# Bias of the first attention as three bfloat16 rows, and the second router's logits moved into the stage before

**Profile.** How to read it: one execution, slowest core, us unless ns; L and a number is a source line. 1 busy time by engine, 2 the same in 40 slices (tenths; PEclk the granted TensorE clock), 3 DMA queues, 4 the chain that set the end, 5 groups by cost and what they waited for, 6 DMA issues and landing times. The chain is left out here.

```text
span 1671.5 us, 36037 instructions
## 1 busy us (share of the span) xinstructions
PE 1448.9 (87%) x13060; PEld 883.3 (53%) x13060; DVE 1121.1 (67%) x2654; ACT 702.0 (42%) x949; POOL 414.5 (25%) x717
## 2 busy tenths in 40 slices
PE   6895999999999788499999989999967864697797
PEld 4553666666666444134434334434327762696697
DVE  5996555555556698687868768778637755464467
ACT  2211233333223255436656556566644423425214
POOL 1332000000000254413222222322323441608302
PEclk9997999999999899679999999999989986898799
DMA  5000000000000154411201211120012226221203
GB/s 169 1 1 1 0 1 0 0 0 0 0 0 0 47 169 150 98 31 26 35 22 21 37 26 21 22 39 2 3 57 95 95 66 163 56 55 41 52 4 54
DMA packets 91543, 69.35 MB, mean 41 GB/s; under 512 B 49781, under 2 KB 72054, under 8 KB 91126
## 3 DMA queue, kind: packets, MB, share of 16 engines
q1 hardware_dynamic: 90662, 66.94, 16.1%
q10 hardware_dynamic: 720, 0.26, 0.1%
HBM read 43.66 MB, written 23.13 MB: 40 GB/s over the span
## 5 line engine op out<-in xcount | busy, mean ns | idle before, releaser
L1267 DVE TENSOR_REDUCE MP<-PS 128x1 f32<-128x512 f32 (+3 forms) x768 | 382.9, 551 | 103.5 <-PE PS L1408 64.4
L1384 ACT ACTIVATE PT<-PS 128x1024 f32<-128x1024 f32 (+3 forms) x384 | 290.1, 811 | 161.2 <-PE PS L1454 160.5
L1404 PE MATMUL PS<-KS,QS 96*128 96x512 bf16 (+3 forms) x768 | 240.1, 346 | 28.4 <-DMA KS<-qk_parts 21.3
L1454 PE MATMUL PS<-QS,KS 99*128 99x512 bf16 (+3 forms) x768 | 189.7, 331 | 14.6 <-issue 7.8
L1352 POOL TENSOR_SCALAR_AFFINE_SELECT PT<-PT 128x256 f32<-128x256 f32 x256 | 102.0, 407 | 369.0 <-ACT PT L1384 367.3
L716 ACT ACTIVATE SG<-PS 128x1024 f32<-128x1024 f32 x72 | 73.7, 1023 | 259.6 <-PE PS L759 259.5
L1404 PEld LDWEIGHTS PS<-KS,QS 96*128 96x128 bf16 x768 | 71.1, 98 | 203.6 <-DVE MP L1267 112.4
L664 DVE TENSOR_TENSOR HH<-PS,SG 128x1024 f32<-128x1024 f32 x72 | 88.1, 1224 | 132.8 <-PE PS L765 132.7
L1431 PE MATMUL PS<-PT,VG 128*32 128x512 f32 (+3 forms) x1536 | 163.7, 498 | 5.9 <-POOL PT L1352 5.5
L748 PEld LDWEIGHTS PS<-WD,HH 128*128 128x128 f32 x1152 | 138.7, 192 | 30.6 <-issue 30.6
L748 PE MATMUL PS<-WD,HH 128*128 128x128 f32 x1152 | 138.9, 275 | 0.0
(11 more groups left out here) (308 smaller groups left out, 2403.6 us busy)
## 6 DMA issues: line engine op xcount, KB each, us to landing
future_v<-VF SPq DMA_DIRECT2D x8, 1024.0 KB, 4.3
VF<-future_v SPq DMA_DIRECT2D x8, 1024.0 KB, 6.4
qk_parts<-PARTS SPq DMA_DIRECT2D x24, 256.0 KB, 2.6
QS<-qk_parts SPq DMA_DIRECT2D x96, 64.0 KB
KS<-qk_parts SPq DMA_DIRECT2D x96, 64.0 KB
XR<-ht_mid SPq DMA_DIRECT2D x8, 512.0 KB, 18.4
h<-H SPq DMA_DIRECT2D x8, 256.0 KB, 2.3
H<-h SPq DMA_DIRECT2D x8, 256.0 KB, 2.9
```

Source lines behind the costliest of these rows:

```text
L1267: nc.vector.reduce_max(c.MP[:, t, half, h:h + 1], c.PS[:, max_bank(u), 0:w], X_AXIS).then_inc(max_taken, 1)
L1384: nc.scalar.activation(c.PT[:, u % 2, p, :, 0:w], c.PS[:, 2 * p:2 * p + 2, 0:w], ACT.Exp).then_inc(exp_done, 1)
L1404: last = nc.tensor.matmul(c.PS[:, bank, 0:w], c.QS[0:KM, slot, h, t * P:(t + 1) * P], c.KS[0:KM, slot, h, 512 * half:512 * half + w], star ...
L1454: mm = nc.tensor.matmul(c.PS[:, h, 0:w], c.KS[0:KA, g, h, s * P:(s + 1) * P], c.QS[0:KA, g, h, first:first + w], start=True, stop=True)
```

**Old kernel.**

| | us |
|---|---|
| median of 3 runs (lowest to highest) | 1679.05 (1679.04 to 1679.32) |
| the profiled execution's own time | 1673.22 |
| its span | 1671.5 |
| busy in the span: PE, PE weight load, DVE, ACT, POOL | 1448.9, 883.3, 1121.1, 702.0, 414.5 |
| stretch 60 to 100 us (linear attention): PE, DVE busy of 40 us | 35.71, 36.97 |
| stretch 1535 to 1560 us (down_logits and the start of route): PE, DVE, ACT, POOL busy of 25 us | 17.86, 8.83, 13.37, 8.54 |
| mean granted TensorE clock of the span | 0.932 |

**Computes.**

```python
def _L0_attn_ref(x, wq, bq, wk, bk, wv, bv, wo, bo):     # x: 4 x 1024 x 128, f32
    Q = (x @ wq + bq) ...; K = (x @ wk + bk) ...; V = (x @ wv + bv) ...
    Q, K = elu(Q) + 1, elu(K) + 1
    kv = cumsum(K outer V); Z = 1 / (Q . cumsum(K) + 1e-6)
    return ((Q . kv) * Z) @ wo + bo

def kmoe(x_flat, W_router, A, B, scale, bias, d_in1, d_in2, d_out1, d_out2, top_k):
    logits = x_flat @ W_router.T
    vals, idx = jax.lax.top_k(logits, top_k)
    probs = jax.nn.softmax(vals, axis=-1)
    xs = x_flat.reshape(-1, d_in1, d_in2)
    Y = jnp.einsum('nkoi,nij,nkpj->nkop', A[idx], xs, B[idx])
    out = jnp.einsum('nkop,nk->nop', Y, probs).reshape(-1, d_out1 * d_out2)
    return out * scale + bias
h = kmoe(x_flat, W_up, A_up, B_up, scale_up, bias_up, 32, 32, 64, 64, 2)    # 512 rows
h = gelu(h)
y = kmoe(h, W_down, A_down, B_down, scale_down, bias_down, 64, 64, 32, 32, 2)
```

**Patch.** The bias is loaded into all partitions over ScalarE's queue ahead of its other loads; VectorE makes of it a bfloat16 tile BPART whose rows 0, 32 and 64 are three parts that add up to the float32 bias, and a tile BONES that is 1 in these rows and 0 elsewhere; the bias matmul of the linear attention takes these two. The stage `down_logits` is gone: `kronecker_up` makes the logits in two halves of 128 columns, the first once four groups are laid out, the second once all eight are. It also makes the split, whose second difference was on GpSimd and is now on VectorE.

```diff
 def setup(nc, m, c, dram):
-    bias = [(c.BQKV[0:1, 0:64], dram["L0_attn_bq"].rearrange("(o n) -> o n", o=1)), ...
+    bias = [(c.BQKV[:, 0:64], dram["L0_attn_bq"].partition_broadcast(P)), ...
         def _(sp):
...
-            sp.wait_ge(bias_set, 1)
-            for dst, src in bias:
-                sp.dma_start(dst, src).then_inc(loaded, 16)
         def _(act):
+            for dst, src in bias:
+                act.dma_start(dst, src).then_inc(bias_loaded, 16)
             for dst, src in loads:
         def _(dve):
-            nc.vector.memset(c.BQKV[:, :], 0.0).then_inc(bias_set, 1)
+            dve.wait_ge(bias_loaded, 16 * 3)
+            nc.vector.tensor_copy(c.BPART[:, :], c.BQKV[:, :]).then_inc(bias_parts, 1)
+            dve.wait_ge(bias_parts, 1)
+            for o, n in ((32, 32), (64, 64)):
+                nc.vector.tensor_tensor(c.BQKV[o:o + n, :], c.BQKV[o:o + n, :], c.BPART[o:o + n, :], ALU.subtract
+                                        ).then_inc(bias_parts, 1)
+            dve.wait_ge(bias_parts, 3)
+            for o, n in ((32, 32), (64, 64)):
+                nc.vector.tensor_copy(c.BPART[o:o + n, :], c.BQKV[o:o + n, :]).then_inc(bias_parts, 1)
+            dve.wait_ge(bias_parts, 5)
+            nc.vector.tensor_tensor(c.BPART[64:128, :], c.BQKV[64:128, :], c.BPART[64:128, :], ALU.subtract)
+            nc.vector.memset(c.BONES[:, :], 0.0).then_inc(bias_parts, 1)
+            dve.wait_ge(bias_parts, 6)
+            for o in range(0, 96, 32):
+                nc.vector.memset(c.BONES[o:o + 1, :], 1.0)
             dve.wait_ge(silu_done, 1)
 def linear_attention(...):
                         nc.tensor.matmul(o, c.HT[:, b, :], c.WQKV[:, :], start=True, stop=False)
-                        last = nc.tensor.matmul(o, c.ONES[:, :], c.BQKV[:, :], start=False, stop=True)
+                        last = nc.tensor.matmul(o, c.BONES[:, :], c.BPART[:, :], start=False, stop=True)
 def kronecker_up(nc, m, c, dram):
+    split = Split(nc, m, c, "ku", rows_down(c), c.down_loaded, 8)
+    def logits(sb, blocks):
+        for o in range(64):
+            y = 64 * (o % 2)
+            for r in range(2):
+                z = 64 * r
+                last = nc.tensor.matmul(
+                    c.PS[y:y + 64, 1 + r, sb * SB:(sb + 1) * SB].rearrange("p (q n) -> p q n", n=GROUP),
+                    c.WD[z:z + 64, o, :], c.HL[z:z + 64, blocks, o, :], start=(o < 2), stop=(o >= 62))
+        return last
         def _(dve):
...
+            split.subtract_first(dve)
+            for n, (rows, two, low) in enumerate(split.tables):
+                dve.wait_ge(split.low, n + 1)
+                nc.vector.tensor_tensor(low[0:E1, :], rows[0:E1, :], low[0:E1, :], ALU.subtract)
         def _(act):
...
+            act.wait_ge(c.down_loaded, 16 * 8)
+            for rows, two, low in split.tables:
+                nc.scalar.copy(two, rows).then_inc(split.first, 1)
+            for n, (rows, two, low) in enumerate(split.tables):
+                act.wait_ge(split.rest, n + 1)
+                nc.scalar.copy(low[0:E1, :], rows[0:E1, :]).then_inc(split.low, 1)
+            rows, two, low = split.tables[0]
+            nc.scalar.copy(two[E1:P, :], rows[E1:P, :])
+            act.wait_ge(s["logit_mm"], NSB)
+            nc.scalar.copy(c.LT[:, :].rearrange("p (r n) -> p r n", r=2), c.PS[:, 1:3, 0:PAIRS])
+            rows, two, low = split.tables[1]
+            nc.scalar.copy(two[E1:P, :], rows[E1:P, :])
         def _(pe):
...
+            pe.wait_ge(c.wd_loaded, 16 * 2 * NQ)
+            pe.wait_ge(s["y_out"], NQ - 1)
+            for sb in range(NSB):
+                blocks = slice(sb * NQ // NSB, (sb + 1) * NQ // NSB)
+                pe.wait_ge(s["laid"], (sb + 1) * NQ // NSB)
+                logits(sb, blocks).then_inc(s["logit_mm"], 1)
-def down_logits(nc, m, c):
...
-            m.stage(down_logits, c)
```

More of the change, by code:

```diff
@@ L98, in setup @@
 def setup(nc, m, c, dram):
-    loaded, cond_loaded, bias_set = m.sem("loaded"), m.sem("cond_loaded"), m.sem("bias_set")
+    loaded, cond_loaded = m.sem("loaded"), m.sem("cond_loaded")
+    bias_loaded, bias_parts = m.sem("bias_loaded"), m.sem("bias_parts")
     silu_done, bc_done, masks = m.sem("silu_done"), m.sem("bc_done"), m.sem("masks")
@@ L103, in setup @@
     rows_mm, rows_out, fix = m.sem("rows_mm"), m.sem("rows_out"), m.sem("fix")
-    bias = [(c.BQKV[0:1, 0:64], dram["L0_attn_bq"].rearrange("(o n) -> o n", o=1)),
-            (c.BQKV[0:1, 64:128], dram["L0_attn_bk"].rearrange("(o n) -> o n", o=1)),
-            (c.BQKV[0:1, 128:256], dram["L0_attn_bv"].rearrange("(o n) -> o n", o=1))]
+    bias = [(c.BQKV[:, 0:64], dram["L0_attn_bq"].partition_broadcast(P)),
+            (c.BQKV[:, 64:128], dram["L0_attn_bk"].partition_broadcast(P)),
+            (c.BQKV[:, 128:256], dram["L0_attn_bv"].partition_broadcast(P))]
     loads = [
@@ L126, in _ @@
                          ).then_inc(loaded, 16)
-            sp.wait_ge(bias_set, 1)
-            for dst, src in bias:
-                sp.dma_start(dst, src).then_inc(loaded, 16)
-            sp.wait_ge(loaded, 16 * (len(loads) + 1 + len(bias)))
+            sp.wait_ge(loaded, 16 * (len(loads) + 1))
         @block.gpsimd
@@ L2144, in kronecker_up @@
     names = ("w_mm", "w_out", "gath_mm", "gath_dve", "gath_act", "one_mm", "t_out", "two_mm", "y_out", "x_laid",
-             "gelu_out")
+             "gelu_out", "laid", "logit_mm")
     s = {n: m.sem("ku_" + n) for n in names}
     HOT = c.OHT[:, :, :].rearrange("p k (s r n) -> p k s r n", s=NSB, r=2)
+    split = Split(nc, m, c, "ku", rows_down(c), c.down_loaded, 8)
     def gather(table, n):
@@ L2215, in _ @@
                 pool.wait_ge(s["gelu_out"], q + 1)
-                nc.gpsimd.tensor_copy(c.HL[:, q, :, :], c.HD[:, q * GROUP:(q + 1) * GROUP, :].rearrange("p n o -> p o n"))
+                nc.gpsimd.tensor_copy(c.HL[:, q, :, :], c.HD[:, q * GROUP:(q + 1) * GROUP, :].rearrange("p n o -> p o n")
+                                      ).then_inc(s["laid"], 1)
         @block.vector
@@ L2581, in build @@
                     c.KVP, c.PROD = t.sb("KVP", [P, 2, B, 512]), t.sb("PROD", [P, B, 512])
+                    c.BPART, c.BONES = t.sb("BPART", [P, 256], BF16), t.sb("BONES", [P, P], BF16)
                     c.POSV, c.LOWER = t.sb("POSV", [P, B, 128]), t.sb("LOWER", [P, P])
```

**After the run.** The edit saved 0.77% of the run time.

| | before | changed |
|---|---|---|
| median of 4 runs, us (lowest to highest) | 1679.18 (1679.04 to 1679.58) | 1666.50 (1665.49 to 1667.12) |
| the profiled execution's own time and span, us | 1673.22, 1671.5 | 1666.53, 1664.8 |

The ratio is 0.9923 (95% interval 0.9907 to 0.9939): 12.7 us less, or between 10.2 and 15.6. The two traced spans differ by only 6.7 us. So the traces are cut at four points that every kernel here has: the start of the linear attention (GpSimd's clearing of KSUM), the first eviction of the experts' logits, VectorE's last eviction of the way up, and the first matmul of the last stage.

A forecast was written before the change was run, and what follows sets the result against it. The prediction took VectorE to set the pace in the linear attention, and the logits and ScalarE's last cast to bound the end. 1679.05 - 6 - 8 = 1665 us, range 1659.5 to 1671.

The forecast's parts named there:

- Linear attention, 6 us foreseen: Linear attention: 5 of 7.2 us of VectorE's waits for running sums and 1 of 4.1 in the first chunk go.
- the rest of TensorE's 10 us: Linear attention: TensorE sheds about 10 us of work, what exceeds the ended waits being hidden under VectorE.
- Setup, nothing foreseen: Setup: about ten more small VectorE operations, ahead of a load wait ending at 6.6 us anyway, count nothing.
- The way down, 8 us foreseen: Logits and split at the end: stage ends about 1545.3 us after ScalarE's last cast, against 1553.6, giving 8 us.
- just inside: End of the way up: the split's casts and differences end near 1542 us, the logits at about 1542.5.
- The rival, a lower clock in the linear attention: Linear attention: TensorE's granted clock falls, a third of 120 us at half clock adding some 30 us, 1695; slower 0.03.

The follow-up runs named there:

- the way down alone: Logits in two halves within the way up and both differences on VectorE, bias left float32, against the kernel before: 1672.94 us, ratio 0.9945.

**Why the prediction of 1665 us came out close, and where its steps were off.**

The kernel takes 12.7 us less (1679.18 to 1666.50) for two reasons that the traces and single runs show apart. In the linear attention the bfloat16 bias takes TensorE 0.11 us of its time where the float32 one took 0.43, so that VectorE no longer waits 0.82 us in nearly every chunk for the running sums: the stretch fell from 147.7 to 141.1 us. At the end, half of the second router's logits run within the stage before, beside GpSimd's last layout copies, and no barrier stands ahead of the other half: the stretch from the last eviction of the way up to the last stage fell from 39.95 to 34.0 us (38.96 in the kernel with the bias alone, whose tail is unchanged). Against this the setup grew by 2.5 us. With the bias part alone the kernel took 1673.9 us, with the way down alone 1672.9, beside 1679.6 for the kernel before, all on a second chip; together the parts give 12.3 us. These medians have intervals of 1.7 to 9.4 and 5.5 to 12.9 us, so it is the stretches of the traces that give each part its size.

**Linear attention, 6 us foreseen: right.** The prediction said that VectorE sets the pace, that only the wait for the sums can be won, and that the rest of TensorE's 10 us is hidden. The stretch fell by 6.6 us, 1.3 of it in the first chunk, and TensorE's busy time by 8.7 (112.0 to 103.4). With the bias matmuls left out altogether it was 140.6 us, 0.5 below the changed kernel's. A wait of 0.33 us for GpSimd took up part of what was freed.

**Setup, nothing foreseen: the step that failed.** The prediction set the ten small operations of VectorE against a wait for loads "that ended at 6.6 us anyway", and took that end as fixed. The ten operations were indeed hidden: TensorE's second group of matmuls, which needs VectorE's work behind them, came 2.58 us behind its first in both kernels. But the end of the wait moved: three broadcast loads of the bias, issued first, pushed the modulation weights back, and Silu started at 8.5 us. With these loads behind the weight loads, or behind Silu, Silu started at 7.0 and 6.9 us. TensorE's first wide matmuls at the end of the stage were slower too (1.27 us for the first pair of records against 0.81, at a granted clock of 1.00 in both), for a reason that is not shown. The linear attention started at 20.4 us, and not at 17.9. But the cost is not simply that of an order: moved back, the bias landed at 13.6 and 16.0 us, issued behind the 2 MB input, the ten operations then took their 3.2 us in the open, and the linear attention started at 25.9 and 22.7 us.

**The way down, 8 us foreseen, 5.9 traced: right in its mechanism, mis-sized.** The second half of the logits was foreseen at 6.9 us and took 7.2, GpSimd's last layout copy ended 8.6 us behind the start of the last eviction and not 8.0, and ScalarE's last cast did end the stage. Two larger terms were missed. First, the split was said to end "just inside" the logits. It did not: the first difference on VectorE took 4.64 us and not 2.29, for GpSimd's last layout copy still ran. With that copy cut short it took 2.28. The Trainium skill, page "SBUF — State Buffer", section "Who interferes with whom", says that a VectorE instruction with two SBUF inputs contends with a GpSimd instruction that reads SBUF, and that one of them fully blocks. This trace agrees: the difference (bfloat16 subtracted from float32, both in SBUF) began at 1532.94, GpSimd's last copy ended at 1535.43, and the difference ended at 1537.58, nearly one undisturbed length behind it. But it cost only 1.1 us of the 2.35, since the logits end 0.9 us ahead of their eviction. Second, the next stage's first matmuls ran at the lower granted clock, 0.50 (1.2 GHz) and 1.94 us for eight records against 1.00 and 1.08: 0.9 us given back. TensorE had been idle for 4.2 us before them, and for 1.4 us in the kernel before.

**The sum.** Foreseen were 14 us. The touched stretches give 10.0 by the two traces, the medians 12.7 with an interval from 10.2 to 15.6. The setup's 2.5 us and the 2.1 missed at the end are in part made up in the total by some 2.7 us that no touched stretch shows, so that the total came out closer to 14 than the parts did: that is luck. The stretch between them, with no changed instruction, took 1361.8 us in the traced execution of before and 1365 to 1374 in all seven others. So that trace was a short one, and this may account for the gap; it is not shown that it does. All seven others hold a part of the change, so a small effect of the change on that stretch is not excluded by traces; the medians, which fell by more than the touched stretches did, speak against a cost there.

**The rival, a lower clock in the linear attention: it came, at a small size.** The prediction gave it 30 us. In the changed kernel's trace the granted clock fell to a mean of 0.76 between 92 and 99 us, with VectorE's wait of 0.82 us back in that one chunk, which took 15.37 us and not 14.69; then it was 1.00 again, until the attention's last matmuls. So the dip cost 0.7 us, as one chunk in eight had it. All six traces of kernels with less bias work on TensorE have such a dip between 35 and 120 us, and neither of the two with the float32 bias has one. In three of these traces (the bias loads moved back, in two ways, and the last layout copy cut short) a second dip came between 123 and 134 us, the last chunk's wait for the running sums was 1.74 us and not 0.47, and the stretch took 142.6 to 142.8 us and not 141.1 to 141.3. So where two dips came, they went with about 2 us, and not with 30.

**What to carry to other kernels.**

An engine that is nearly as busy as the one that sets the pace costs by its place in the order: price a cut of its work by the waits that it ends, and stop counting where they are gone. A stage drawn into the one before brings its work beside other work: look for a VectorE instruction with two SBUF inputs beside a GpSimd copy, and for what the next stage finds TensorE's clock at. A small load that is put first in a queue is paid by whoever waits for a load of another queue, and put last it lands behind the large ones, with the work that it feeds behind it; give it a time of its own in the sum. And before two single traced spans are compared, cut them at common instructions: here one unchanged stretch differed by as much as the parts of the change.

**What the runs showed of the hardware.**

- VectorE's 128x2048 difference of two SBUF tiles took 2.28 to 2.29 us alone and 4.24 to 4.64 us (five traces) where a GpSimd copy between SBUF tiles was under way at its start; in each case it ended 2.15 us behind the copy. The profile shows this as a longer instruction and not as a wait. With ScalarE's cast beside it and no copy it took 2.28 us.
- Three loads to 128 partitions, 128 KB in all, issued first on ScalarE's queue (0.8 to 2.2 us), delayed Silu, which waits for 768 KB of weights issued on SyncE's queue at 1.8 to 2.7 us, by 1.4 to 1.9 us (8.5 us against 6.6 to 7.1).
- With the bias matmuls in float32 the granted clock stayed at 1.00 from 31 to 120 us, in both traces; with them in bfloat16 it dipped once between 35 and 120 us for a few us, in all five. One such dip went with 0.7 us more, one ahead of the last chunk with 1.3 us.
- The next stage's eight small matmul records took 1.94 us at a granted clock of 0.50 behind 3.3 to 4.2 us in which TensorE was idle (six traces), and 1.08 us at 1.00 behind 1.4 us (two traces).
- In a kernel of 1670 us an unchanged stretch took 1361.8 to 1374.0 us over eight traces, a wider spread than either half of this change brings. The kernel with the last copy cut short took 1675.1 us at a mean granted clock of 0.922 and 1663.3 to 1663.8 us at 0.931 to 0.932.
